# One attention kernel: per-head score matmuls on quarters of TensorE, and sums of squares taken in pieces

## The diff under test

Each 128-row score tile is made by two matmuls in place of one: head s uses contraction rows 64s to 64s+63 of `qT` and `kT` and writes output rows 64s to 64s+63. `qz`, its 12 DMAs per image and its clearing are gone; `qT` has two buffers. The DMAs of `ql` (slot 0) stay. Square moves from slot 9 to slot 8, the first GpSimd addition is split in two halves in slots 8 and 9, the second moves to slot 0 of the next image and the last three to slot 1.

```diff
-QDMAS = 2 * (PAIRS + 1)
+QDMAS = 2
...
-        qT = sb("qT", [128, PAIRS, TOK])
-        dstage = qT[:, 0:RC + 1, :]
+        qT = [sb(f"qT{i}", [128, PAIRS, TOK]) for i in range(2)]
+        dstage = qT[0][:, 0:RC + 1, :]
...
-        qz = [sb(f"qz{i}", [128, PAIRS, RC, 2, DH]) for i in range(2)]
...
-                    for p in range(PAIRS):
-                        sp.dma_start(qz[par][rows, p, :, s, :],
-                                     qT[rows, p, 0:RC * DH].rearrange("k (c r) -> k c r", c=RC)).then_inc(q_spread, 16)
...
                     for j, (p, c) in enumerate(DUOS[g]):
-                        o_ap = s_view[g % 2][:, j, :]
-                        mm(o_ap, qz[par][:, p, c], kT[par][:, p, :], start=True, stop=False)
-                        last = mm(o_ap, id_b[:], diag_b[:, c, :], start=False, stop=True)
+                        for s in range(2):
+                            rows = slice(s * DH, (s + 1) * DH)
+                            mm(s_view[g % 2][rows, j, :], qT[par][rows, p, c * DH:(c + 1) * DH], kT[par][rows, p, :],
+                               start=True, stop=False)
+                        last = mm(s_view[g % 2][:, j, :], id_b[:], diag_b[:, c, :], start=False, stop=True)
...
-                    if g == 9 and ahead:
+                    if g == 8 and ahead:
                         square(b + 2)
...
-            def sums(n):
-
-                pool.wait_ge(squared, n + 1)
-                P.tensor_tensor(xq[0:KWIN, :, 0:4], xq[0:KWIN, :, 0:4], xq[0:KWIN, :, 4:8], ALU.add).then_inc(sq_step, 1)
-                pool.wait_ge(sq_step, 2 * n + 1)
+            def sums4(n, i):
+
+                if i == 0:
+                    pool.wait_ge(squared, n + 1)
+                t = xq[0:KWIN, i * GRID * NBLK // 2:(i + 1) * GRID * NBLK // 2, :]
+                P.tensor_tensor(t[:, :, 0:4], t[:, :, 0:4], t[:, :, 4:8], ALU.add).then_inc(sq_step, 1)
+
+            def sums2(n):
+
+                pool.wait_ge(sq_step, 3 * n + 2)
                 P.tensor_tensor(xq[0:KWIN, :, 0:2], xq[0:KWIN, :, 0:2], xq[0:KWIN, :, 2:4], ALU.add).then_inc(sq_step, 1)
-                pool.wait_ge(sq_step, 2 * n + 2)
...
             def sums_end(n):
+                pool.wait_ge(sq_step, 3 * n + 3)
...
                     if g == 0 and past and follows:
+                        sums2(n)
+                    if g == 1 and first:
+                        sums4(1, 0)
+                        sums4(1, 1)
+                        sums2(1)
+                    if g == 1 and follows:
                         sums_end(n)
-                    if g == 1 and first:
-                        sums(1)
-                        sums_end(1)
...
-                    if g == 9 and left > 1:
-                        sums(b + 2)
+                    if g >= 8 and left > 1:
+                        sums4(b + 2, g - 8)
```

More of the change, by code:

```diff
@@ L289, in spread_q @@
                     rows = slice(s * DH, (s + 1) * DH)
-                    for p in range(PAIRS):
-                        sp.dma_start(qz[par][rows, p, :, s, :],
-                                     qT[rows, p, 0:RC * DH].rearrange("k (c r) -> k c r", c=RC)).then_inc(q_spread, 16)
                     sp.dma_start(ql[par][rows, :].rearrange("p (a r) -> p a r", a=PAIRS)[:, :, s * REST:(s + 1) * REST],
-                                 qT[rows, :, RC * DH:TOK]).then_inc(q_spread, 16)
+                                 qT[par][rows, :, RC * DH:TOK]).then_inc(q_spread, 16)
             sp.wait_ge(init_pool, 1)
@@ L397, in mean_scores @@
                     for p in range(PAIRS):
-                        last = mm(bank[0:hi - lo, j * TOK:(j + 1) * TOK], qT[:, p, lo:hi], kT[par][:, p, :],
+                        last = mm(bank[0:hi - lo, j * TOK:(j + 1) * TOK], qT[par][:, p, lo:hi], kT[par][:, p, :],
                                   start=(p == 0), stop=(p == PAIRS - 1))
@@ L700, in take_unit @@
                     p = u - U_QK
-                    nc.scalar.mul(qT[:, p, :], bank[:, 0:TOK], qs[:, p:p + 1])
+                    nc.scalar.mul(qT[par][:, p, :], bank[:, 0:TOK], qs[:, p:p + 1])
                     last = nc.scalar.copy(kT[par][:, p, :], bank[:, TOK:2 * TOK])
@@ L921, in _ @@
             P.memset(mone[:], -1.0)
-            for t in (q8l, q8r, qz[0], qz[1], ql[0], ql[1]):
+            for t in (q8l, q8r, ql[0], ql[1]):
                 last_set = P.memset(t[:], 0.0)
@@ L1068, in body @@
                         norm2(m)
-                    if g == 9 and left > 1:
-                        sums(b + 2)
+                    if g >= 8 and left > 1:
+                        sums4(b + 2, g - 8)
             pool.wait_ge(init_pool, 2)
-            sums(0)
+            sums4(0, 0)
+            sums4(0, 1)
+            sums2(0)
             sums_end(0)
```

## What the kernel has to compute

```python
mu = patches.mean(axis=-1); var = patches.var(axis=-1)          # sums of squares are needed here
h = (patches - mu) * rsqrt(var + 1e-5) * gamma + beta; h = h @ W.T + b
...
dots = einsum('bhid,bhjd->bhij', q, k) * scale                   # 64 x 12 x 196 x 196
se = dots.mean(axis=1)                                           # mean over heads
dots = where(eye, -inf, dots)
keep = the 147 largest of the 196 in each row
attn = softmax(where(keep, dots, -inf) + se); out = attn @ v
```

## Where the time went without the edit

| what | value |
|---|---|
| median of 3 runs | 5055.97 us (5054.85 to 5057.74) |
| the profiled execution's own time / span | 5048.98 us / 5047.1 us |
| VectorE (DVE) busy | 4873.5 us, 97% |
| TensorE (PE) busy | 4688.2 us, 93% |
| ScalarE (ACT) / GpSimd (POOL) busy | 3028.8 us, 60% / 2866.8 us, 57% |
| DMA `qz<-qT` | 768 issues of 48.0 KB, 2.1 us each to landing |
| queue of all these DMAs, its packets' share of 16 engines' span | 17.6% |
| the chain that ended last | DVE 50%, PE 34%, issue 6%, POOL 5%, ACT 4% |

### One profiled run, no edit

How to read it: one execution, slowest core, us unless ns; L and a number is a source line. 1 busy time by engine, 2 the same in 40 slices (tenths; PEclk the granted TensorE clock), 3 DMA queues, 4 the chain that set the end, 5 groups by cost and what they waited for, 6 DMA issues and landing times.

```text
span 5047.1 us, 103003 instructions
## 1 busy us (share of the span) xinstructions
PE 4688.2 (93%) x28684; PEld 3950.2 (78%) x28684; DVE 4873.5 (97%) x25009; ACT 3028.8 (60%) x8460; POOL 2866.8 (57%) x4758
## 2 busy tenths in 40 slices
PE   5899999999999999999999999999999999999995
PEld 4787887887787888887888788878878878878873
DVE  2899999999999999999999999999999999999996
ACT  2466566566566566566566565665665665665653
POOL 2555655655655655655655555556555556556553
PEclk7999999999999999999999999999999999999996
DMA  3111111112112112112112112112211211211100
GB/s 81 24 29 24 27 28 25 27 24 29 27 22 31 27 22 31 27 23 30 27 23 30 27 23 29 28 23 29 29 23 27 30 22 27 31 23 27 29 16 3
DMA packets 322675, 136.39 MB, mean 27 GB/s; under 512 B 222383, under 2 KB 321621, under 8 KB 321877
## 3 DMA queue, kind: packets, MB, share of 16 engines
q1 hardware_dynamic: 322100, 129.80, 17.6%
HBM read 81.53 MB, written 9.63 MB: 18 GB/s over the span
## 4 chain that ended last, share of the span: by engine, by line
DVE 50%; PE 34%; issue 6%; POOL 5%; ACT 4%; SPq 0%; DMA 0%; POOLq 0%; DVEq 0%; ACTq 0%
DVE sc L1199 24%; DVE m L1194 21%; PE TOKB L345 11%; PE PROJ L378 3%; DVE z L1220 3%; PE AVB L456 3%; PE S L429 2%; PE PROJ L398 2%; PE PTB L441 2%; PE S L424 2%; PE PROJ L387 1%; PE PROJ L411 1%; ACT x_side L671 1%; PE TOKB L354 1%; DVE bn L1141 1%
## 5 line engine op out<-in xcount | busy, mean ns | idle before, releaser
L1199 DVE MATCH_REPLACE8 sc<-m,sc 128x196 f32<-128x196 f32 (+1 forms) x7296 | 2438.4, 337 | 0.0
L1194 DVE MAX8 m<-sc 128x8 f32<-128x196 f32 (+1 forms) x7296 | 2206.7, 341 | 48.3 <-ACT xs L728 48.3
L998 POOL TENSOR_TENSOR xs<-xs,se 128x392 f32<-128x392 f32 x576 | 586.5, 1018 | 1051.0 <-ACT xs L728 1051.0
L735 ACT ACTIVATE z<-z,mn 128x196 f32<-128x196 f32 (+1 forms) x1216 | 547.0, 455 | 443.9 <-DVE mn L1220 441.1
L345 PE MATMUL TOKB<-w_tok,x_side 128*98 128x193 f32 x3072 | 673.9, 373 | 0.0
L1005 POOL TENSOR_TENSOR rv<-rs,mone 128x2 f32<-128x2 f32 (+1 forms) x640 | 446.1, 697 | 396.3 <-ACT z L735 396.3
L345 PEld LDWEIGHTS TOKB<-w_tok,x_side 128*98 128x98 f32 x3072 | 649.5, 307 | 4.3
L378 PE MATMUL PROJ<-xnT,w_qkv 96*128 96x196 f32 x3072 | 604.4, 350 | 3.0 <-ACT xnT L698 0.8
L345 PE MATMUL TOKB<-w_tok,xw 128*98 128x193 f32 x3072 | 564.3, 337 | 29.4 <-DVE w_tok L1121 20.0
L1008 POOL TENSOR_SCALAR z<-z,rv 128x196 f32<-128x196 f32 (+1 forms) x1216 | 542.3, 457 | 63.6
L345 PEld LDWEIGHTS TOKB<-w_tok,xw 128*98 128x98 f32 x3072 | 538.2, 254 | 39.8 <-DVE w_tok L1121 20.3
(11 more groups left out here) (164 smaller groups left out, 7809.3 us busy)
## 6 DMA issues: line engine op xcount, KB each, us to landing
xw<-in_x SPq DMA_DIRECT2D x384, 182.0 KB
qz<-qT SPq DMA_DIRECT2D x768, 48.0 KB, 2.1
out_tokens<-o SPq DMA_DIRECT2D x64, 147.0 KB
xw<-in_x SPq DMA_DIRECT2D x384, 7.0 KB
w_tok<-in_wcorner SPq DMA_DIRECT2D x1, 2304.0 KB
ql<-qT SPq DMA_DIRECT2D x128, 6.0 KB, 1.9
w_qkv<-in_wqkv SPq DMA_DIRECT2D x1, 1728.0 KB
xq<-in_wcenter SPq DMA_DIRECT2D x1, 1152.0 KB
```

Source lines behind the costliest of these rows:

```text
L735: last = A(z[i][0:rows, j, :], z[i][0:rows, j, :], ACT.Exp, bias=mn[i][0:rows, j:j + 1], scale=-1.0, accum_out=rs[i][0:rows, j:j + 1])
L998: ins = P.tensor_tensor(t[:], t[:], m_, ALU.add)
L1194: V.max(top[0:rows, t, :], t_sc[0:rows, j, :]).then_inc(steps, 1)
L1199: V.match_replace(out=t_sc[0:rows, j, :], in_to_replace=top[0:rows, t, :], in_values=t_sc[0:rows, j, :], imm_value=-BIG).then_inc(steps, 1)
```

## Measured

Change in run time: +3.9%.

The changed kernel took 5255.04 us in the median of four runs (5254.02 to 5256.35), against 5056.03 us before. The ratio is 1.0393, with a 95% interval of 1.0375 to 1.0411: about 199 us slower. The profiled execution took 5256.35 us, its span was 5254.5 us, and TensorE's mean granted clock fell from 0.968 to 0.958.

The account below looks back on a forecast made before the run. VectorE was taken to bound the kernel; about -5 us at the start and about +4 in the middle gave 5054 us, with 5034 to 5085 holding it 8 times in 10.

Parts of the forecast that it names:

- small loss in the middle: Middle of the run: added matmuls lengthen VectorE's wait for `h`, part of it hidden; about +4 us in the sum.
- Cutting the sums of squares into pieces moves GpSimd work for which nobody waits: GpSimd's sums of squares: splitting them moves only work off the path; no cost was put on it.
- VectorE sets the time, and only its waits can change: Middle stretch: VectorE is busy 995 of 1000 us, so the change can gain only what VectorE still waits for.
- The wait for `h` is where a delay would show: Layer norm statistics waiting for GpSimd's `h`, 18.6 us: could grow by up to 0.25 us per image, 16 us in all.
- A tile costs 0.03 us more: Score tiles: two 64x64 matmuls for one 128x128 cost about 0.03 us more if quarters overlap, 0.54 us per image.
- The strongest way to the slower side: TensorE: quarters do not overlap, each tile costs 0.376 us more, 433 us in all; TensorE limits, time about 5230 us.
- The gain at the start: First slot, waiting 4.4 us for its DMA once: a shorter queue saves 3 to 8 us, about -5 in the sum.

Follow-up runs that it names:

- the quarters alone: The whole change with the Square and GpSimd's additions put back as in the kernel before; 5061.8 us, ratio 1.0061 against the kernel before.

## Afterwards

### Why the prediction was wrong

I predicted 5054 us, between 5034 and 5085, as the sum of a small gain at the start and a small loss in the middle. Measured were 5255.04 us.

The step that failed is "Cutting the sums of squares into pieces moves GpSimd work for which nobody waits". It counted this half of the change as GpSimd work and put it at nothing. The change also moves ScalarE's Square from slot 9 to slot 8, ahead of the copy of the turned probabilities, and TensorE does wait for that copy. **This is the main cause.** With that one line moved in the kernel before and nothing else, the kernel took 5202.56 us, 1.030 times the kernel before. With GpSimd's additions left undivided and the quarters and the Square's new place kept, the ratio was 1.047; with the quarters alone, which differ from that kernel in the Square's line only, 1.006. With the Square put back in slot 9 in the whole change, the ratio fell from 1.039 to 1.017.

The mechanism is in the traces. Before, ScalarE had 1.28 us of slack behind the copy; the Square takes 2.81 us. TensorE stood still for 1.30 us in the image looked at, 81.5 us over the run. In most images its granted clock then went to 0.50, and the untouched matmuls of slot 0 grew from 373 to 478 ns in the mean. All this lies on the stretch that ends in `h`, for which VectorE waited 208.9 us between 400 and 4900 us instead of 18.6.

Point by point:

- VectorE sets the time, and only its waits can change: for this change the counting was right. Its idle time grew by 229.5 us, its busy time fell by 22.1, and the spans differ by 207.4. It does not hold for every order: with the Square in slot 8 behind the copies, VectorE's wait for `h` was gone, but its last instruction of a turn took 536 ns instead of 361, and the kernel took 1.029 times the kernel before.
- The wait for `h` is where a delay would show: right as the place, but its growth was put at up to 16 us, and it was 190.3.
- A tile costs 0.03 us more: mis-sized. The quarters overlap (four records in 0.55 us), but at each step from the quarters to the full-width mask the weight load stands idle for 0.28 us. A tile went from about 0.43 to 0.67 us, 0.24 more. For 18 tiles that is 4.3 us per image. Most of it did not reach the time: with the quarters alone the kernel lost 0.6%. Between 1000 and 4500 us the granted clock was 1.00 there instead of 0.98, which gives part of it back. With the quarters of a slot's two tiles next to each other, one mask ahead of them and one behind, so that half of the steps between the two shapes are left, the kernel took 0.993 of the time before.
- The strongest way to the slower side was given as "quarters do not overlap", with 5230 us (its own terms, 433 us less the 48 us free in each 1000, on top of 5056, come to about 5247). The measured time came near that by chance, not in that way: the quarters do overlap.
- The gain at the start: the wait of 4.4 us for the DMA of slot 0 is gone in the trace after; so small a gain cannot be seen in the time.

What stays open: with the Square back in slot 9, the later additions and the quarters together still stood at 1.017 (1.012 to 1.022), above the 1.006 of the quarters alone. The profiled execution shows VectorE's last instruction of a turn longer by 23 ns; the longer runs have no trace. Nor is it shown why the clock fell after this standstill of TensorE and not after others of the same length.

### What to carry to other kernels

Look in a diff for what stands behind each moved instruction in its own engine's program, and who waits for that: the engine that seems idle (ScalarE was at 60%) can hold up the critical one when a 2.81 us instruction is put in front of a copy with 1.28 us of slack. If matmuls on quarters of the array are used, keep them next to each other, and give what accumulates onto them the same shape, rather than switching for each tile: here either took the kernel with the quarters alone from 5062 us to below 5000.

### What the runs showed that was not expected

A short standstill of TensorE cost more than itself. The wait of 1.30 us was followed by three microseconds at a granted clock of 0.50, which stretched twelve matmul records of slot 0 from 2.19 to 3.52 us; a wait of 1.27 us elsewhere in the same image was not followed by a fall. With the quarters alone, TensorE did more work, and between 1000 and 4500 us its mean granted clock was 1.00 instead of 0.98.

VectorE's instruction that reads two tensors took 0.34 us alone and 1.16 us while a GpSimd addition ran. With the Square moved behind ScalarE's copies, GpSimd waited for it and its next additions came late, beside these instructions in each image: their mean went from 361 to 536 ns, and VectorE looked fully busy. The Trainium skill, "SBUF — State Buffer", SBUF: two separate sides, describes a port pair that a VectorE instruction with two SBUF inputs and a GpSimd one hold in turn; these rows agree, but no run here moved that instruction alone.
